# Mixing matrices of a fused adaptive-mixing and FFN kernel: built per tile on Pool instead of by matmuls and copies ahead of the loop

## The chip, the cores and the metric

The kernel runs on one core of a Trainium2 chip. The metric is the device time of one execution in microseconds (us); of several runs the median is given. Engines are named as the profile names them: PE is TensorE, DVE is VectorE, ACT is ScalarE, POOL is GpSimd, SP is SyncE, which issues most of the DMAs here.

## What is computed

Everything is float32. There are 128 samples of 32 channels by 512 features. A small network turns each sample's condition vector into attention weights `att` over K = 8 kernels; the 32x32 channel-mixing matrix of the sample is the weighted sum of the 8 kernels, and so is its bias:

```
h   = gelu(cond @ W0 + b0);  h = gelu(h @ W1 + b1)
att = softmax(h @ W2 + b2)                        # [128, 8]
agg_w = einsum('bk,koi->boi', att, weight)        # [128, 32, 32]
agg_b = att @ bias_k                              # [128, 32]
y   = einsum('boi,bih->boh', agg_w, x) + agg_b[:, :, None]
```

The FFN then works on every row `y` of 512 features: a base product with `W_base` (512x512), a low-rank part (`ax`, 16 columns) whose core is mixed from 8 experts by a softmax of 8 router logits, and the residual:

```
result = y @ W_base.T + b_base
ax = y @ A_w.T;  probs = softmax(y @ router_w.T)
mixed  = sum_e probs[e] * (ax @ cores[e])
out = x + result + 2 * mixed @ B_w.T
```

## The kernel before, in words

A tile is 4 samples by 32 channels, 128 rows of 512 features; there are 32 tiles. Work has two parts: a setup that builds everything the tiles share, and a loop over the tiles. Each engine runs its own hand-written instruction list, and lists are tied by semaphores; an engine works through its list strictly in order, so what stands behind a wait waits too.

**Setup.** PE, ACT and DVE compute `att` in turn (lines 454 to 466 on PE, 604 to 612 on ACT, 753 to 773 on DVE). SP loads `W_base` in four column blocks (`load_wb`, 512-byte pieces), block 0 early, blocks 1 to 3 only behind three SBUF-to-SBUF copies that stack the high and low parts of the kernels into `kwS` (line 256). PE transposes `W_base` block by block (`transposes_w`, line 446); ACT takes the high part (`high_w`, line 588), DVE the low part (`low_w`, printed as line 680 of the helper `low`). The mixing matrices of all 128 samples come from 32 matmuls (line 483) into PSUM; ACT and DVE then copy them, 32 partitions at a time, into `ablk`, which holds one block-diagonal 128x128 matrix for each of the 32 tiles (lines 598 and 747). `ablk` was zeroed before by a memset on DVE (751) and one on POOL (347). The matmuls of line 441 (`keep_busy`) compute nothing that is used. The bias of each sample goes through `aggb_col` and through `bias_rows`, the latter by three DMAs (line 293).

**Loop.** For tile t PE runs: the first half of the product of tile t with the split weights (12 matmuls of line 412, 280 columns wide: 256 of the output and 24 of the low-rank and router part), the core product of tile t-1 (425), the mixing of tile t+2 (`mix`, line 395: `x` tile by `ablk`, which gives `y` transposed), the first 3 matmuls of the second half, the tail of tile t-1 (433), the other 9 of the second half, and a transpose of `z` (421). ACT and DVE split `y` into high and low parts, make the softmax (`small`, `nmax`, `eprob`, `rinv`, `z`) and the sum with `x` (`final`, 725). POOL copies three bias rows for each tile (373), once the tail of tile t-2 has released the buffer; DVE's `low_mT` of the tile (the 16x128 form of line 680) waits for that copy, and the tail waits for `low_mT`.

## Time and profile before

| | us |
|---|---|
| median of 3 runs | 172.63 |
| range of the runs | 171.45 to 172.73 |
| the profiled execution's own time | 173.02 |
| its span, first to last instruction | 171.2 |
| PE busy | 162.7 (95%) |
| DVE busy | 95.2 (56%) |
| ACT busy | 63.0 (37%) |
| POOL busy | 20.4 (12%) |

The page gives busy times over the span and forty slices of it; a slice is 4.28 us. PEclk is the clock that TensorE was granted, in tenths of full speed. PE matmuls are pipelined, so a group's busy time is read from the start of its first to the start of what follows it. A DMA row on SPq or POOL is the time that its issue took, not its landing. An engine's idle time in front of an instruction stands in brackets with what ended it.

### The profile page before, as it was taken

What the parts mean: (1) busy time and instruction counts of PE and PEld (TensorE: products, weight loads), DVE (VectorE), ACT (ScalarE), POOL (GpSimd) and SP (SyncE); (2) the same over time, 40 slices, a digit from 0 to 9 for tenths busy, and PEclk for the clock granted to TensorE, in tenths of its full rate; (3) what the DMA queues carried; (4) which work ended last, traced back from release to release, by engine and by line L of the source; (5) the groups of instructions that cost most, each with busy time, mean ns of one, the idle gap of its engine ahead of it and who ended that gap; (6) DMA issues with size and microseconds to landing.
All of it is one profiled execution on the core that took longest, in us unless ns stands there. A gap on an engine that the chain in (4) does not pass through costs nothing.

```text
span 171.2 us, 3738 instructions
## 1 busy us (share of the span) xinstructions
PE 162.7 (95%) x1288; PEld 158.3 (92%) x1288; DVE 95.2 (56%) x266; ACT 63.0 (37%) x199; POOL 20.4 (12%) x54
## 2 busy tenths in 40 slices
PE   6829999999999999999999999999999999999992
PEld 6717899999999999999999999999999999999991
DVE  4755445655555555555555555555555555555553
ACT  3514845633333333333333333333333333333320
POOL 7970000100000000000000000000000000000000
PEclk9995559999999999999999999999999999999999
DMA  2387000473333533223243333333333331111113
GB/s 54 83 209 246 0 0 16 127 247 123 123 123 84 165 120 119 96 109 112 73 156 106 113 112 123 123 123 123 123 123 123 126 123 61 65 61 61 67 57 128
DMA packets 13659, 18.51 MB, mean 108 GB/s; under 512 B 2822, under 2 KB 5538, under 8 KB 13644
## 3 DMA queue, kind: packets, MB, share of 16 engines
q1 hardware_dynamic: 13324, 18.22, 32.4%
q0 software_dynamic: 320, 0.10, 0.4%
q8 instruction: 8, 0.13, 0.3%
q14 instruction: 7, 0.06, 0.1%
HBM read 9.77 MB, written 8.39 MB: 106 GB/s over the span
## 4 chain that ended last, share of the span: by engine, by line
PE 92%; DVE 2%; DMA 2%; SPq 1%; issue 1%; POOL 0%; DVEq 0%; POOLq 0%
PE pm L412 54%; PE px L395 17%; PE pm L433 4%; PE pz L425 4%; DMA Wb_sb<-in_L_ffn_W_base_dram 2%; PE pz L421 2%; PE pm L446 2%; PE pq L412 1%; PE pq L441 1%; DVE kw_h L755 1%; PE px L441 1%; SPq L256 1%; PE pq L483 1%; PE pm L483 1%; PE pq L395 1%
## 5 line engine op out<-in xcount | busy, mean ns | idle before, releaser
L412 PE MATMUL pm<-WT_h,yT_h 128*128 128x280 f32 (+1 forms) x248 | 76.3, 308 | 0.0
L412 PE MATMUL pm<-WT_h,yT_l 128*128 128x280 f32 (+1 forms) x248 | 71.0, 286 | 0.0
L412 PE MATMUL pm<-WT_l,yT_h 128*128 128x280 f32 (+1 forms) x248 | 70.6, 285 | 0.0
L412 PEld LDWEIGHTS pm<-WT_h,yT_h 128*128 128x128 f32 x248 | 46.7, 188 | 0.4 <-DVE out_sb L725 0.3
L412 PEld LDWEIGHTS pm<-WT_l,yT_h 128*128 128x128 f32 x248 | 46.8, 189 | 0.0
L412 PEld LDWEIGHTS pm<-WT_h,yT_l 128*128 128x128 f32 x248 | 46.6, 188 | 0.0
L395 PE MATMUL px<-ablk,x_sb 128*128 (+1 forms) x248 | 33.8, 281 | 0.0
L691 DVE SCALAR_TENSOR_TENSOR small<-wsum_s,aggb_col,pm 128x24 f32<-128x24 f32 x31 | 7.4, 239 | 45.0 <-PE pm L412 45.0
L395 PEld LDWEIGHTS px<-ablk,x_sb 128*128 128x128 f32 x248 | 30.9, 196 | 0.3 <-issue 0.2
L373 POOL CAST tail_s<-bias_rows 3x128 fp32r (+1 forms) x32 | 9.4, 294 | 141.5 <-PE pm L433 123.6
L584 ACT ACTIVATE tail_s<-pz 96x128 fp32r<-96x128 f32 x31 | 8.5, 274 | 46.8 <-PE pz L425 46.8
L725 DVE TENSOR_TENSOR out_sb<-pm,x_sb 128x512 f32<-128x512 f32 x31 | 21.4, 691 | 4.0 <-PE pm L433 2.4
L680 DVE TENSOR_TENSOR yT_l<-px,yT_h 128x512 fp32r<-128x512 f32 (+1 forms) x32 | 21.1, 664 | 1.7 <-ACT yT_h L569 1.7
L579 ACT ACTIVATE zT<-pz 128x128 f32<-128x128 f32 x31 | 8.6, 277 | 35.0 <-PE pz L421 35.0
L569 ACT ACTIVATE yT_h<-px 128x512 fp32r<-128x512 f32 x31 | 18.5, 597 | 4.8 <-PE px L395 3.5
L703 DVE SCALAR_TENSOR_TENSOR z<-small,rinv,eprob 128x128 f32<-128x128 f32 x32 | 11.3, 352 | 3.3
L433 PE MATMUL pm<-tail_w,tail_s 128*128 128x256 f32 x62 | 12.4, 281 | 0.0
L425 PE MATMUL pz<-zT,core 128*96 128x128 f32 x62 | 11.8, 272 | 0.0
L574 ACT ACTIVATE eprob<-small,nmax 128x8 f32<-128x8 f32 x32 | 9.6, 301 | 3.4 <-DVE nmax L695 2.3
L680 DVE TENSOR_TENSOR tail_s<-pz,tail_s 16x128 fp32r<-16x128 f32 x31 | 8.8, 283 | 2.5 <-ACT tail_s L584 0.3
L433 PEld LDWEIGHTS pm<-tail_w,tail_s 128*128 128x128 f32 x62 | 9.5, 188 | 0.1
L425 PEld LDWEIGHTS pz<-zT,core 128*96 128x96 f32 x62 | 9.0, 162 | 0.0
(125 smaller groups left out, 128.3 us busy)
## 6 DMA issues: line engine op xcount, KB each, us to landing
x_sb<-in_x_dram SPq DMA_DIRECT2D x32, 256.0 KB, 2.8
out_dram<-out_sb SPq DMA_DIRECT2D x31, 256.0 KB, 2.0
Wb_sb<-in_L_ffn_W_base_dram SPq DMA_DIRECT2D x4, 256.0 KB, 3.6
out_dram<-out_sb SPq DMA_DIRECT2D x2, 128.0 KB, 1.8
W_sb<-in_L_cond_W_dram SPq DMA_DIRECT2D x2, 64.0 KB, 2.2
cond_sb<-in_cond_dram SPq DMA_DIRECT2D x1, 64.0 KB, 1.9
kwS<-kw_h SPq DMA_DIRECT2D x2, 32.0 KB
bias_rows<-aggb_hl SPq DMA_DIRECT2D x3, 16.0 KB, 2.9
```

What stands on the lines that cost most here:

```text
L373: pool.tensor_copy(tail_s[BIAS:BIAS + 3, par, :], bias_rows[BIAS:BIAS + 3, bass.ds(m * P, P)]).then_inc(brow_ok, 1)
L395: last = pe.matmul(yT_bank(g, j)[:, k * P:(k + 1) * P], x_sb[:, j, k * P:(k + 1) * P], moving, start=True, stop=True)
L412: last = pe.matmul(pm_of(g, j)[:, half, 0:COLS[half]], s[:, j % YBUFS, k, :], w[:, k, half, 0:COLS[half]], start=(k == 0 and n == 0), stop ...
L425: pe.matmul(pmT(g, j), core3[:], zT[:], start=True, stop=True).then_inc(mT_ps, 1)
L433: pe.matmul(pm_of(g, j)[:, half, 0:OH], tail_s[:, par, :], tail_w[:, half * OH:(half + 1) * OH], start=False, stop=True, skip_group_check= ...
L569: act.activation(yT_h[:, j % YBUFS].rearrange("p c t -> p (c t)"), yT_bank(g, j), ACT.Copy).then_inc(yT_h_ok, 1)
L574: act.activation(eprob[:], small[:, R:SM], ACT.Exp, bias=nmax[:, 0:1], accum_out=esum[:, 0:1]).then_inc(eprob_ok, 1)
L579: act.activation(zT[:], pzT(g, j), ACT.Copy).then_inc(zT_ok, 1)
L584: act.activation(tail_s[0:BIAS, j % 2, :], pmT(g, j), ACT.Copy).then_inc(mT_h_ok, 1)
L680: return dve.tensor_tensor(out_, whole, high.bitcast(F32), ALU.subtract)
L703: dve.scalar_tensor_tensor(out=z[:], in0=small[:, 0:R].unsqueeze(1).to_broadcast([P, E, R]), scalar=rinv[:, 0:1], in1=eprob[:].unsqueeze(2 ...
L725: dve.tensor_tensor(out_sb[:, j, :].rearrange("p (h o) -> p h o", h=2), pm_of(g, j)[:, :, 0:OH], x_sb[:, j, :].rearrange("p (h o) -> p h o ...
```

## The change

The mixing matrices are no longer made all at once in the setup. The kernels are laid out once, replicated over the four samples of a tile (`kwrep`, 128 partitions by 8 kernels by 32), by one broadcast copy on DVE (`kw4`), two transposes on PE and one copy on ACT. The attention weights are laid out per tile as a column (`attcol`, 8 values for each tile and partition) by one float32 matmul against a selection matrix. With these the matrix of a tile is a multiply and sums over the 8 kernels, and a masked broadcast that makes it block diagonal. DVE does it for tile 0 (`term0`, `mixed0`, `ablk`); POOL does it for tiles 1 to 31 in five instructions each (`mixing_matrix`), into a ring of four buffers, four tiles ahead. The split into high and low parts, the stacking DMAs, the 32 matmuls, the copies into `ablk` and its two memsets go. The agreed bias is computed from `attm` and `kbblk` by two matmuls.

`W_base` is loaded in row blocks (2 KB pieces), all four at once behind the first weights, and the first four `x` tiles behind them with no wait. Transposes and the splits of block c now write one quarter of both halves' columns. The row sums of `W_base` are done whole, two on DVE and two on ACT. The loads of `b0`, `b1`, `W2`, `b2` are issued by ACT instead of POOL. The first mixing (`mix(0, 0)`) stands before the transposes of blocks 2 and 3. Loop bodies of PE, ACT, DVE and SP stay as they were, but that `mix` waits for `ablk_ok`.

The core of the diff:

```diff
@@ sync @@
-            load_wb(0)
-            sp.wait_ge(kw_h_ok, 1)
-            stack_kw(0, kw_h)
-            stack_kw(1, kw_h)
-            sp.wait_ge(kw_l_ok, 1)
-            stack_kw(2, kw_l)
-            load_wb(1)
-            load_wb(2)
-            load_wb(3)
-            load_x(0, 0)
-            load_x(0, 1)
...
+            for c in range(O // P):
+                load_wb(c)
+            for j in range(4):
+                load_x(0, j)
@@ gpsimd @@
-            pool.memset(ablk[:, TILES // 2:TILES], 0.0).then_inc(ablk_zero_p, 1)
...
+            def mixing_matrix(g, j):
+                m = tile_of(g, j)
+                flat = term[:].rearrange("p k o -> p (k o)")
+                wait_past(pool, ablk_ok, m - 1)
+                wait_past(pool, brow_ok, m - ABUFS)
+                pool.tensor_tensor(term[:], kwrep[:],
+                                   attcol[:, bass.ds(m, 1), :].rearrange("p t k -> p (t k)").unsqueeze(2)
+                                   .to_broadcast([P, KC, CH]), ALU.mult).then_inc(term_ok, 1)
+                pool.wait_ge(term_ok, m)
+                pool.tensor_tensor(flat[:, 0:4 * CH], flat[:, 0:4 * CH], flat[:, 4 * CH:8 * CH],
+                                   ALU.add).then_inc(half_ok, 1)
+                pool.wait_ge(half_ok, m)
+                pool.tensor_tensor(flat[:, 0:2 * CH], flat[:, 0:2 * CH], flat[:, 2 * CH:4 * CH],
+                                   ALU.add).then_inc(quarter_ok, 1)
+                pool.wait_ge(quarter_ok, m)
+                pool.tensor_tensor(flat[:, 0:CH], flat[:, 0:CH], flat[:, CH:2 * CH], ALU.add).then_inc(mixed_ok, 1)
+                pool.wait_ge(mixed_ok, m)
+                wait_past(pool, yT_ps, m - ABUFS + 1)
+                pool.tensor_tensor(ablk[:, j % ABUFS], term[:, 0:1, :].to_broadcast([P, SPT, CH]),
+                                   bmask[:].unsqueeze(2).to_broadcast([P, SPT, CH]), ALU.mult).then_inc(ablk_ok, 1)
...
+            def step(g, j):
+                if real(*ahead(g, j, ABUFS)):
+                    mixing_matrix(*ahead(g, j, ABUFS))
+                if first(g, j):
+                    pool.wait_ge(rows_back, 16 * 3)
+                if real(*ahead(g, j, ABUFS)):
+                    pool.wait_ge(ablk_ok, tile_of(*ahead(g, j, ABUFS)))
+                bias_rows_of(g, j)
+
+            pool.wait_ge(masks_ok, 2)
+            pool.wait_ge(kwrep_ok, 1)
+            pool.wait_ge(attcol_ok, 1)
+            for j in range(1, ABUFS):
+                mixing_matrix(0, j)
+            run(pool, step)
@@ vector @@
-            dve.tensor_copy(kw_h[:], kw[:]).then_inc(kw_h_ok, 1)
+            dve.tensor_copy(kw4[:], kwn[:].unsqueeze(2).to_broadcast([P, KCH, SPT, CH])).then_inc(kw4_ok, 1)
+            dve.wait_ge(ld_kb, 16)
+            dve.wait_ge(masks_ok, 3)
+            dve.tensor_tensor(kbblk[:], ...)
+            dve.wait_ge(ld_ar, 32)
+            dve.tensor_reduce(wsum_a[:], ar_sb[:], AX_X, ALU.add).then_inc(wsum_a_ok, 1)
             sum_w(0)
...
+            dve.wait_ge(attcol_ok, 1)
+            dve.tensor_tensor(term0[:], kwrep[:], attcol[:, 0, :].unsqueeze(2).to_broadcast([P, KC, CH]),
+                              ALU.mult).then_inc(term0_ok, 1)
+            dve.wait_ge(term0_ok, 1)
+            dve.tensor_reduce(mixed0[:], term0[:].rearrange("p k o -> p o k"), AX_X, ALU.add).then_inc(mixed0_ok, 1)
+            dve.wait_ge(mixed0_ok, 1)
+            dve.tensor_tensor(ablk[:, 0], ...).then_inc(ablk0_ok, 1)
```

What now stands in each list, at three places. First PE, from the second block of `W_base` to the mixing of the first two tiles (line 483 are the matmuls that make the matrices, 395 the mixing). Before:

```order
L446 MATMUL pm<-ident,Wb_sb 128x128 x4
L483 MATMUL pq<-attS,kwS 32x128 x8
L483 MATMUL pm<-attS,kwS 32x128 x8
L441 MATMUL px<-ident 128x128 x4
L483 MATMUL pm<-attS,kwS 32x128 x8
L441 MATMUL px<-ident 128x128 x4
L483 MATMUL pq<-attS,kwS 32x128 x8
L446 MATMUL pm<-ident,Wb_sb 128x128 x8
L492 MATMUL pz<-ident,ar_sb 128x24 x4
L395 MATMUL px<-ablk,x_sb 128x128 x4
L395 MATMUL pq<-ablk,x_sb 128x128 x4
```

And of the change, from its layout matmul (line 495) to the mixing of the second tile (`mix` is line 409, `transposes_w` 461, `keep_busy` 456):

```order
L456 MATMUL pq<-ident 128x128 x5
L495 MATMUL pq<-att_t,sel 128x256
L498 MATMUL pz<-tmask,att_s 32x32
L461 MATMUL pm<-ident,Wb_sb 128x128 x4
L456 MATMUL pq<-ident 128x128 x4
L409 MATMUL px<-ablk,x_sb 128x128 x4
L461 MATMUL pm<-ident,Wb_sb 128x128 x8
L509 MATMUL pz<-ident,wsum_a 128x24
L511 MATMUL pz<-attm,kbblk 128x32
L512 MATMUL pz<-kbblk,attm 32x128
L409 MATMUL pq<-ablk,x_sb 128x128 x4
```

The 32 matmuls and the padding between them are gone, and the first mixing has moved ahead of the last two blocks of `W_base`.

Second DVE, from the copy of `condT` to the low part of the first block. Before:

```order
L753 COPY condT<-pz 128x128
L755 CAST kw_h<-kw 128x64
L680 TENSOR_TENSOR kw_l<-kw,kw_h 128x64
L737 TENSOR_REDUCE wsum_parts<-Wb_sb 128x4
L762 TENSOR_TENSOR clog<-pz,b_bc 128x8
L764 TENSOR_REDUCE cnmax<-clog 128x1
L766 RECIPROCAL crinv<-csum 128x1
```

Of the change, from behind the broadcast copy `kw4` to the first multiply for the matrix of tile 0:

```order
L759 TENSOR_TENSOR kbblk<-kbrep,skmask 32x128
L762 TENSOR_REDUCE wsum_a<-ar_sb 24x1
L742 TENSOR_REDUCE wsum_col<-Wb_sb 128x1
L767 TENSOR_TENSOR clog<-pz,b_bc 128x8
L769 TENSOR_REDUCE cnmax<-clog 128x1
L742 TENSOR_REDUCE wsum_col<-Wb_sb 128x1
L772 RECIPROCAL crinv<-csum 128x1
L774 SCALAR_TENSOR_TENSOR att_t<-cexp,crinv,tmask 128x256
L777 SCALAR_TENSOR_TENSOR att_s<-cexp,crinv,sel 128x32
L684 TENSOR_TENSOR WT_l<-pm,WT_h 128x4x128
L684 TENSOR_TENSOR WT_l<-px,WT_h 128x4x24
L785 TENSOR_TENSOR term<-kwrep,attcol 128x256
```

`kbblk`, which waits for a load of POOL's queue, and the sum of the small weights now stand ahead of `clog`.

Third POOL. Before, its list behind the split of `b_base` was the bias copies alone:

```order
L354 MEMSET core 128x96
L355 MEMSET tail_w 128x512
L357 MEMSET tail_s 32x256
L361 CAST bb_hl<-bb_row 1x512
L363 TENSOR_TENSOR bb_hl<-bb_row,bb_hl 1x512
L373 CAST tail_s<-bias_rows 3x128 x8
```

Now each copy of the first tiles has a matrix in front of it, and the first copy four:

```order
L342 TENSOR_TENSOR bb_hl<-bb_row,bb_hl 1x512
L352 TENSOR_TENSOR term<-kwrep,attcol 128x256
L356 TENSOR_TENSOR term<-term 128x128
L359 TENSOR_TENSOR term<-term 128x64
L362 TENSOR_TENSOR term<-term 128x32
L365 TENSOR_TENSOR ablk<-term,bmask 128x128
```

Four such groups of five stand ahead of the copy for tile 0, and one more ahead of each later copy.

## Rows read from the trace of the kernel before

**Rows 1.** The page: busy times over the span, and granted clock in 40 slices.
```profile
PE 162.7 (95%) x1288; PEld 158.3 (92%) x1288; DVE 95.2 (56%) x266; ACT 63.0 (37%) x199; POOL 20.4 (12%) x54
PEclk9995559999999999999999999999999999999999
```

**Rows 2.** The chain of waits, in order of time: start us, us, what.
```profile
96.57 1.07 PE pm L412 x9
...
101.00 1.07 PE pm L412 x9
```

**Rows 3.** Stretches: length, busy us of each engine, PEclk, DMA share, GB/s.
```profile
9.70:12.10 2.40, 0.00 (x0) 0.00 (x0) 0.45 (x4) 0.24 (x1) 1.44 (x4) 1.00 1.02 244
12.10:13.00 0.90, 0.89 (x4) 0.72 (x4) 0.68 (x1) 0.00 (x0) 0.90 (x1) 0.50 1.16 299
```

**Rows 4.** Timeline of PE, setup and tile 0: start us, us, engine, instruction.
```profile
19.07 1.97 PE L446 MATMUL pm<-ident,Wb_sb 128*128 128x128 f32 x8
...
21.52 2.08 PE L395 MATMUL px<-ablk,x_sb 128*128 128x128 f32 x8
...
23.38 1.92 PE L395 MATMUL pq<-ablk,x_sb 128*128 128x128 f32 x8
...
25.23 0.39 PE L501 MATMUL pz<-kwS,attS 24*128 24x32 f32 x1
...
25.93 0.40 PE L412 MATMUL pm<-WT_h,yT_h 128*128 128x280 f32 x1
...
28.13 1.13 PE L395 MATMUL px<-ablk,x_sb 128*128 128x128 f32 x8
```

**Rows 5.** Timeline of DVE in the setup.
```profile
4.19 2.22 DVE L755 CAST kw_h<-kw 128x64 fp32r<-128x64 f32 x1
...
6.59 0.68 DVE L737 TENSOR_REDUCE wsum_parts<-Wb_sb 128x4 f32<-128x512 f32 x1
...
7.34 0.17 DVE L762 TENSOR_TENSOR clog<-pz,b_bc 128x8 f32<-128x8 f32 x1
...
8.46 0.16 DVE L766 RECIPROCAL crinv<-csum 128x1 f32<-128x1 f32 x1 [0.76 <-ACT cexp L612]
...
9.82 0.16 DVE L776 CAST kb_h<-kb 128x2 fp32r<-128x2 f32 x1
```

**Rows 6.** Timeline of POOL in the setup.
```profile
2.95 0.54 POOL L343 DMA_DIRECT2D W_sb<-in_L_cond_W_dram  x1
...
4.54 1.82 POOL L347 MEMSET ablk<- 128x2048 f32 x1
...
11.05 0.60 POOL L361 CAST bb_hl<-bb_row 1x512 fp32r<-1x512 f32 x1 [0.82 <-DMA bb_row<-in_L_ffn_b_base_dram]
...
11.74 1.27 POOL L363 TENSOR_TENSOR bb_hl<-bb_row,bb_hl 1x512 fp32r<-1x512 f32 x1
```

**Rows 7.** Timeline of ACT in the setup, copies out of PSUM.
```profile
8.33 0.58 ACT L588 ACTIVATE WT_h<-pm 128x512 fp32r<-128x512 f32 x1
...
9.68 0.27 ACT L615 ACTIVATE attS<-pz 24x128 fp32r<-24x128 f32 x1 [0.77 <-PE pz L470]
```

**Rows 8.** The page, DMA issues: count, KB each, median us to landing.
```profile
Wb_sb<-in_L_ffn_W_base_dram SPq DMA_DIRECT2D x4, 256.0 KB, 3.6
...
b_bc<-in_L_cond_b_dram POOLq DMA_DIRECT2D x1, 4.0 KB, 2.9
```

**Rows 9.** Timeline of DVE in tile 1: the first `low_mT`.
```profile
33.13 0.28 DVE L680 TENSOR_TENSOR tail_s<-pz,tail_s 16x128 fp32r<-16x128 f32 x1
```

**Rows 10.** Timeline of one turn of the loop: DVE, then PE, then POOL, then DVE.
```profile
100.61 0.35 DVE L703 SCALAR_TENSOR_TENSOR z<-small,rinv,eprob 128x128 f32<-128x128 f32 x1
...
101.91 0.27 PE L421 MATMUL pz<-ident,z 128*128 128x128 f32 x1
...
101.24 0.29 POOL L373 CAST tail_s<-bias_rows 3x128 fp32r x1 [4.20 <-PE pm L433]
...
104.78 0.16 DVE L700 RECIPROCAL rinv<-esum 128x1 f32<-128x1 f32 x1
```

More of the change, by code:

```diff
@@ L13 @@
 GROUP = 8
-WARM = {"start": 9, "condT": 3, "h1": 2, "h2": 4, "clog": 9, "agg2": 4, "agg3": 4}
+WARM = {"start": 9, "condT": 3, "h1": 1, "h2": 2, "clog": 5, "wide": 4, "ablk": 8}
 def adaln_ffn(nc, x, cond, W0, b0, W1, b1, W2, b2, weight, bias_k, W_base, b_base, A_w, B_w,
@@ L74, in adaln_ffn @@
         crinv = sb("crinv", [P, 1])
-        att = sb("att", [P, KC])
-        att_h = sb("att_h", [P, KC], F32R)
-        att3 = sb("att3", [P, 3, KC])
-        attS = sb("attS", [STACK, P], F32R)
-        kw = sb("kw", [P, KW])
-        kw_h = sb("kw_h", [P, KW], F32R)
-        kw_l = sb("kw_l", [P, KW], F32R)
-        kb = sb("kb", [P, KB])
-        kb_h = sb("kb_h", [P, KB], F32R)
-        kb_l = sb("kb_l", [P, KB], F32R)
-        kwS = sb("kwS", [STACK, CH + 1, CH], F32R)
-        ablk = sb("ablk", [P, TILES, SPT, CH])
-        aggb_hl = sb("aggb_hl", [P, 2, CH], F32R)
+        tmask = sb("tmask", [P, TILES])
+        sel4 = sb("sel4", [P, SPT])
+        sel = sb("sel", [P, SPT, CH])
+        bmask = sb("bmask", [P, SPT])
+        skmask = sb("skmask", [SK, SPT])
+        att_t = sb("att_t", [P, TILES, KC])
+        att_s = sb("att_s", [P, SPT, KC])
+        attcol = sb("attcol", [P, TILES, KC])
+        attm = sb("attm", [SK, TILES])
+        kwn = sb("kwn", [P, KCH, CH])
+        kw4 = sb("kw4", [P, KCH, SPT, CH])
+        kwrep = sb("kwrep", [P, KC, CH])
+        kbrep = sb("kbrep", [SK, CH])
+        kbblk = sb("kbblk", [SK, SPT, CH])
+        term0 = sb("term0", [P, KC, CH])
+        mixed0 = sb("mixed0", [P, CH])
+        term = sb("term", [P, KC, CH])
+        ablk = sb("ablk", [P, ABUFS, SPT, CH])
+        aggb_hl = sb("aggb_hl", [TILES, 2, P], F32R)
         aggb_col = sb("aggb_col", [P, TILES])
@@ L155, in adaln_ffn @@
         ld_ar, ld_bw, ld_bb = sem("ld_ar"), sem("ld_bw"), sem("ld_bb")
-        ld_wb = [sem(f"ld_wb{k}") for k in range(DC)]
+        ld_wb = [sem(f"ld_wb{c}") for c in range(O // P)]
         ld_cores = sem("ld_cores")
@@ L374, in bias_rows_of @@
                                  bias_rows[BIAS:BIAS + 3, bass.ds(m * P, P)]).then_inc(brow_ok, 1)
-            for j in range(GROUP):
-                bias_rows_of(0, j)
-            with pool.Fori(1, GROUPS) as g:
-                for j in range(GROUP):
-                    bias_rows_of(g, j)
+            def step(g, j):
[12 more added lines that the diff above has]
+            run(pool, step)
         @block.tensor
@@ L392, in mix @@
                     wait_past(pe, yT_l_ok, t - 1)
-                moving = ablk[:, bass.ds(t, 1), :, :].rearrange("p t s o -> p (t s o)")
+                if first(g, j):
+                    pe.wait_ge(ablk0_ok, 1)
+                else:
+                    pe.wait_ge(ablk_ok, t)
+                moving = ablk[:, j % ABUFS].rearrange("p s o -> p (s o)")
                 for k in range(DC):
@@ L406, in product @@
                     wait_past(pe, yT_l_ok, tile_of(g, j))
+                if first(g, j):
+                    pe.wait_ge(wT_l_ok, DC // 2 * (half + 1))
                 for k in range(k0, k1):
@@ L458, in _ @@
             pe.matmul(pz[:, P:2 * P], W0_sb[:], condT[:], start=True, stop=True).then_inc(h1_ps, 1)
+            pe.wait_ge(kw4_ok, 1)
+            for c in range(KCH):
+                last = pe.transpose(kwrep_ps[:, c * P:(c + 1) * P], kw4[:, c].rearrange("p s i -> p (s i)"), ident[:])
+            last.then_inc(kwrep_ps_ok, 1)
             keep_busy(WARM["h1"])
@@ L751, in _, with low_w, sum_w @@
-            dve.memset(ablk[:, 0:TILES // 2], 0.0).then_inc(ablk_zero_d, 1)
+            def low_w(c):
+                dve.wait_ge(wT_h_ok, c + 1)
+                cols = slice(c % 2 * P, (c % 2 + 1) * P)
+                low(WT_l[:, :, c // 2, cols], w_banks[c].rearrange("p (k o) -> p k o", k=DC),
+                    WT_h[:, :, c // 2, cols]).then_inc(wT_l_ok, 1)
+            def sum_w(c):
+                dve.wait_ge(ld_wb[c], 16)
+                dve.tensor_reduce(wsum_col[:, c:c + 1], Wb_sb[:, c, :], AX_X, ALU.add).then_inc(wsum_d_ok, 1)
```

263 lines of the change are left out of this document (109 added, 154 removed).

## Prediction, written before the changed kernel was run

> **What bounds the kernel now.** I read the page first. PE is busy 95% of the span, and its granted clock is full but for three of forty slices [rows 1]. The chain of waits says how the loop runs: from a group of nine matmuls (the end of the second half of a product) to the same group one tile later it is 101.00 - 96.57 = 4.43 us [rows 2], all on PE, 31 such turns. Nothing but PE's own work shortens the loop. The rest is the setup: the first matmul of tile 0's product starts at 25.93 [rows 4]. So a change pays by what it takes off these 25.93 us, and costs by what it adds to any turn of 4.43.
>
> The stretches show what the setup loses. From 9.70 to 12.10 PE does nothing while the second block of `W_base` arrives, with the DMA engines full; in the next stretch PE's granted clock is 0.50, which is 1.2 GHz of 2.4 [rows 3], and PEclk reads 5 for three slices [rows 1]. Eight transposes of `W_base` then take 1.97, and one mixing 2.08 and 1.92, where the mixing of tile 2, behind the recovery, takes 1.13 [rows 4].
>
> **The change, part by part.** The sum follows the one chain that must be done before tile 0's product: attention, layout, matrix of tile 0, mixing, product.
>
> *To `clog`.* `clog` ran on DVE at 7.34 [rows 5]. Ahead of it stand now two more instructions, and `kbblk` waits for the third DMA of POOL's list. POOL issued its third at 2.95, and such a broadcast load landed 2.9 after its issue [rows 6, 8]: 5.85. Then `kbblk` (0.28, as the `low_mT` of 128 columns [rows 9]), `wsum_a` and the sum of a block, both 512 wide at 0.68 [rows 5], and some 0.15 between them: 7.65, or 0.3 late. `kw4`, a copy from SBUF to SBUF, replaces `kw_h`. That CAST of 64 columns took 2.22 where `kb_h` took 0.16, and it ended when POOL's memset (4.54 + 1.82 = 6.36) did [rows 5, 6]. POOL's list has that memset no longer, but six DMA issues and three small memsets run through the same time, and PE's transposes of `kw4` now stand ahead of the second matmul of the attention. Bounds are 0 and the 2.06 that `kw_h` lost. I take 0.35, nearer to zero since the long memset is gone. `clog` at 8.0. The loads of `b0` to `b2` issue earlier than before; ACT's four issues end before its first gelu, and cost nothing while that has its 3 us of cover.
>
> *`clog` to `attcol`.* From `clog` to `crinv` it was 1.12, with 0.76 of DVE idle in it [rows 5], which hides the second row sum of 0.68: 9.1. `att_t` is 256 wide; `z`, 128 wide, took 0.35 and a 512-wide row 0.68 [rows 5, 10], so 0.5: 9.8. The layout matmul (float32, 256 columns) I put at 0.65, between one of 0.39 and a mixing of 1.13 [rows 4], with the step to it: 10.5. ACT's copy of 256 columns lies between 0.27 and 0.58 [rows 7]: 0.4, done at 11.0. Transposes and high and low parts of block 0 lie beside this on the other engines.
>
> *Matrix of tile 0.* Three DVE instructions, 256, 256 and 128 wide, at 0.45, 0.45 and 0.3 with 0.1 between: 1.3. POOL starts its first multiply in the same moment. How long the two hold each other no row shows for these forms: 0 at best; at worst one POOL operation each for two of them, 1.2. I take 0.4, since `kb_h` ran in 0.16 in a stretch where POOL was busy 1.44 of 2.40 [rows 3, 5], so not every meeting costs. `mix(0, 0)` at 12.7, where it was at 21.52: 8.8 earlier.
>
> *To the product.* Before, 25.93 - 21.52 = 4.41 for two mixings and three small matmuls at half clock [rows 4]. Now eight transposes come in between. At full clock: two mixings at 1.0 (the row of 1.13 less the overlap at its end), eight transposes at half of 1.97, the small matmuls at 0.7 (25.93 - 25.23): 3.7, with steps 3.9. The high and low parts of tile 0 (0.6 + 0.75) fit into it. Product at 16.6: 9.3 earlier. `W_base` and x no longer wait for anything: blocks landed 3.6 after issue [rows 8], and 1.5 MB ahead of and with the first x tile at the 244 GB/s of [rows 3] is 6.1 us; counted from the block's issue at 2.6 and 2.5 of latency (3.6 less the 1.1 that 256 KB take at that rate) it is 11.2, 1.5 before it is needed.
>
> *The loop.* PE's list is the same in every turn. POOL gets five instructions per tile. The one row of a POOL TENSOR_TENSOR is 1.27 for 512 elements, and a CAST as wide took 0.60, against 0.29 for 128 [rows 6, 10], which makes about 0.19 fixed. So (1.27 - 0.19) / 512 = 2.1 ns an element: 0.73, 0.46, 0.33, 0.26 and 0.46 for 256, 128, 64, 32 and 128 elements, 2.24. Steps between dependent ones are 0.09 (11.74 less 11.65) [rows 6]; five make 2.7 for a matrix, 3.1 with the bias copy of 0.29. A turn is 4.43, so this hides; cover gone, each us above it costs 31. Upper bound, with 0.25 for each of six steps: 4.0.
>
> The Trainium skill ("GPSIMD Engine Reference", section on performance versus the Vector engine) speaks against elementwise work on this engine, about 2.6 cycles an element for two inputs, estimated 2.2 ns; the row gives 2.1 net of the fixed part, and by either the turn stays hidden.
>
> *Start of POOL's chain.* Bias copy 0 now stands behind four matrices: 11.0 + 4 x 2.75 + 0.4 = 22.4 with its step. `low_mT` of tile 0 was at 33.13, which is 7.2 behind the product's start [rows 4, 9]: 23.8 now. Spare 1.4, so a matrix may cost 3.1; at 3.5 it is 1.6 late. I take 0.2 (bounds 0 and 1.8).
>
> **Sum.** 9.3 - 0.2 = 9.1 off an own time of 173.02: 163.9. The median of the runs is 172.63, 0.4 below, so 163.5.
>
> **The rivals.**
> 1. *PE stays or falls cold.* Before, the clock fell behind 2.4 us with nothing on PE [rows 3]. Now PE has gaps of under 1.5 us by my times, while `W_base` lands early; but between 9 and 12.7 it is busy for perhaps 2 us only. At half clock the 3.7 above become about 6.8, and the layout matmul 0.5 more: 3.6 later, 167. Chance 0.17.
> 2. *The setup is late.* `kbrep` lands in a full DMA queue, `kw4` is held as `kw_h` was, POOL's first chain is late: 1 to 3.5 us in sum, 164.8 to 167. For it speaks that DVE's list is one queue and every surprise in it counts. 0.17.
> 3. *POOL and DVE hold each other in the loop.* In the row of `kw_h` a DVE copy waited out a POOL instruction. `z` and `rinv` are the like in the loop. `z` ends at 100.96 and PE takes it at 101.91, 0.95 to spare [rows 10]. POOL's chain starts behind its copy, at 101.55, and by 2.7 ends at 104.3, ahead of `rinv` at 104.78 [rows 10]; only in the first turns, where POOL catches up, do they meet, and one operation (0.73) is under 0.95. If both `rinv` and `z` wait in a third of the turns, 0.5 us each: 5 more, 168.5. 0.08.
> 4. *POOL becomes the bound, and the kernel is slower.* The matrix, its five waits and the copy take over 4.43. Break-even is 4.43 + 9.1 / 31 = 4.72; at 5.0 it is 0.57 x 31 = 17.7 less 9.1: 181. It needs steps of 0.4 between POOL's instructions, above any in the rows; for the waits on a register in the loop I have only the 0.24 from the tail's end at 101.00 to the copy [rows 2, 10]. 0.06.
> 5. *Nothing is pulled forward*, because another wait (x, the low parts, bias rows) ends where the old one did: 171 to 173. No row names one. 0.03.
>
> Rival 3 is a rule of the Trainium skill too ("SBUF — State Buffer", on the shared port pair: an exclusive lock, taken by a VectorE instruction in a 2-port mode or with two SBUF inputs against one of GpSimd, for the whole instruction). The 2.22 us row of `kw_h` agrees with it.
>
> My forecast has the other 0.49. The measurement can tell about 1% (1.7 us) from no change. Faster by over 1%: 0.49 + 0.17 + 0.17 + 0.05 of rival 3 = 0.88; slower: 0.07; the rest 0.05. The range must take rivals 1 and 2 and half of what is beyond: 161.8 (no holds at all, and steps at their lower ends) to 168.
>
> **What will show it.** The first product matmul near 16.6 and turns of 4.43 behind it; PEclk 10 throughout (rival 1: a 5); `clog` near 8.0 (rival 2: at 9 or later); POOL groups of 2.7 per tile and POOL busy near 31 x 2.24 + 10 = 80 us; no `[... <-POOL]` wait in front of PE, and none of over 0.3 in front of `low_mT` or `z`. I am wrong if a turn is longer than 4.43 (rivals 3, 4) or if PE waits for `ablk`.

## The result and the profile after

Four timed runs of the changed kernel have a median of 165.93 us (165.71 to 166.94), four of the kernel before on the same chip 172.04: a ratio of 0.9656, 95% interval 0.9591 to 0.9721. A second set (`again`) gave 164.72 against 171.51, 0.9599 (0.9537 to 0.9661). Forecast were 163.5 and a range of 161.8 to 168. The sign and the range held; the gain was 6.1 and 6.8 us, where 9.1 were summed. The ratios leave out the slower executions of a kernel, over 1.5% above its fastest one, and the execution that the prediction was worked out from is such a one.

The profiled execution took 165.82 with a span of 162.8. Its page, busy times and granted clock, against [rows 1]:

```profile
PE 157.6 (97%) x1252; PEld 154.0 (95%) x1252; DVE 90.5 (56%) x257; ACT 58.6 (36%) x183; POOL 80.3 (49%) x204
...
PEclk9999999999999999999999999999999999999998
```

POOL works four times as long as before, at 80.3 us where 80 was forecast, and the three slices at half clock are gone. The page's costliest groups (out<-in, count | busy us, mean ns of one | idle ahead of them) give POOL's new work and DVE's `z`:

```profile
L352 POOL TENSOR_TENSOR term<-kwrep,attcol 128x256 f32<-128x256 f32 x31 | 19.3, 623 | 8.1 <-POOL tail_s L373 4.0
L356 POOL TENSOR_TENSOR term<-term 128x128 f32<-128x128 f32 x31 | 14.3, 461 | 2.4
L365 POOL TENSOR_TENSOR ablk<-term,bmask 128x128 f32<-128x128 f32 x31 | 12.4, 400 | 3.1 <-POOL term L362 1.3
L707 DVE SCALAR_TENSOR_TENSOR z<-small,rinv,eprob 128x128 f32<-128x128 f32 x32 | 11.6, 361 | 3.2
```

The chain of waits through the loop, in the form of [rows 2]:

```profile
96.92 1.08 PE pm L427 x9
...
101.36 1.08 PE pm L427 x9
```

A turn is 4.44, on PE alone, as before. The timeline of PE in the setup stands against [rows 4]:

```profile
10.29 1.12 PE L495 MATMUL pq<-att_t,sel 128*128 128x256 f32 x2
...
13.59 1.52 PE L409 MATMUL px<-ablk,x_sb 128*128 128x128 f32 x8
...
17.72 0.37 PE L427 MATMUL pm<-WT_h,yT_h 128*128 128x280 f32 x1
...
22.21 0.27 PE L436 MATMUL pz<-ident,z 128*128 128x128 f32 x1
...
156.55 0.27 PE L436 MATMUL px<-ident,z 128*128 128x128 f32 x1
```

The first and the last transpose of `z` in the kernel before:

```profile
30.63 0.27 PE L421 MATMUL pz<-ident,z 128*128 128x128 f32 x1
...
165.02 0.27 PE L421 MATMUL px<-ident,z 128*128 128x128 f32 x1
```

The product starts at 17.72, where it was at 25.93 [rows 4]. From the first transpose of `z` to the last it is 156.55 - 22.21 = 134.34; in the kernel before it was 165.02 - 30.63 = 134.39. So the gain was made ahead of the loop, and the loop neither gained nor lost. DVE's setup, against [rows 5]:

```profile
4.19 0.28 DVE L756 COPY kw<-kwn 128x256 f32<-128x256 f32 x1
...
6.98 0.28 DVE L759 TENSOR_TENSOR kbblk<-kbrep,skmask 32x128 f32<-32x128 f32 x1 [2.50 <-DMA kbrep<-in_L_cond_bias_k_dram]
...
8.37 0.14 DVE L767 TENSOR_TENSOR clog<-pz,b_bc 128x8 f32<-128x8 f32 x1
...
9.41 0.66 DVE L774 SCALAR_TENSOR_TENSOR att_t<-cexp,crinv,tmask 128x256 f32<-128x256 f32 x1
...
11.86 0.43 DVE L785 TENSOR_TENSOR term<-kwrep,attcol 128x256 f32<-128x256 f32 x1 [0.86 <-ACT attcol L624]
12.32 0.60 DVE L788 TENSOR_REDUCE mixed<-term 128x32 f32<-128x256 f32 x1
12.95 0.49 DVE L790 TENSOR_TENSOR ablk<-mixed,bmask 128x128 f32<-128x128 f32 x1
```

`kw4`, for which the prediction set 0.35 aside, was not held (0.28, where `kw_h` took 2.22). The wait of 2.50 for `kbrep` is longer than forecast, and `clog` stands behind it in DVE's list.

The profiled execution is the one with the shortest span and the fullest clock of the four: 162.8 us at a mean granted clock of 0.995. The other three had spans of 163.8, 163.9 and 164.3, all at 0.978. No trace of them was kept; what they may have met is taken up under `no_warm`.

### The profile page after: what moved, and what is told of

Same layout as the page of the kernel before. It is cut to its first block, busy times and chain, and to the rows that moved or that the text cites. A ratio compares the mean times of both kernels' runs of the same rounds, so it can differ in the third digit from the quotient of the medians.

```text
span 162.8 us, 3839 instructions
## 1 busy us (share of the span) xinstructions
PE 157.6 (97%) x1252; PEld 154.0 (95%) x1252; DVE 90.5 (56%) x257; ACT 58.6 (36%) x183; POOL 80.3 (49%) x204
## 4 chain that ended last, share of the span: by engine, by line
PE 96%; DVE 1%; issue 1%; POOL 0%; ACT 0%; DVEq 0%; POOLq 0%; ACTq 0%
PE pm L427 57%; PE px L409 17%; PE pm L448 5%; PE pz L440 4%; PE pq L456 3%; PE pz L436 2%; PE pm L461 2%; PE pq L427 1%; PE pq L409 1%; PE pq L495 1%; PE pz L481 0%; PE pz L473 0%; PE pz L485 0%; PE px L489 0%; DVE out_sb L729 0%
## 5 line engine op out<-in xcount | busy, mean ns | idle before, releaser
L373 POOL CAST tail_s<-bias_rows 3x128 fp32r<-3x128 f32 (+1 forms) x32 | 9.3, 291 | 54.0 <-PE pm L448 53.7
L409 PE MATMUL px<-ablk,x_sb 128*128 128x128 f32 x248 | 33.2, 277 | 0.0
L352 POOL TENSOR_TENSOR term<-kwrep,attcol 128x256 f32<-128x256 f32 x31 | 19.3, 623 | 8.1 <-POOL tail_s L373 4.0
L356 POOL TENSOR_TENSOR term<-term 128x128 f32<-128x128 f32 x31 | 14.3, 461 | 2.4
L365 POOL TENSOR_TENSOR ablk<-term,bmask 128x128 f32<-128x128 f32 x31 | 12.4, 400 | 3.1 <-POOL term L362 1.3
L359 POOL TENSOR_TENSOR term<-term 128x64 f32<-128x64 f32 x31 | 10.0, 322 | 2.4
```

The costliest lines, as they stand in the source:

```text
L352: pool.tensor_tensor(term[:], kwrep[:], attcol[:, bass.ds(m, 1), :].rearrange("p t k -> p (t k)").unsqueeze(2) .to_broadcast([P, KC, CH]), ...
L356: pool.tensor_tensor(flat[:, 0:4 * CH], flat[:, 0:4 * CH], flat[:, 4 * CH:8 * CH], ALU.add).then_inc(half_ok, 1)
L359: pool.tensor_tensor(flat[:, 0:2 * CH], flat[:, 0:2 * CH], flat[:, 2 * CH:4 * CH], ALU.add).then_inc(quarter_ok, 1)
L365: pool.tensor_tensor(ablk[:, j % ABUFS], term[:, 0:1, :].to_broadcast([P, SPT, CH]), bmask[:].unsqueeze(2).to_broadcast([P, SPT, CH]), ALU ...
L409: last = pe.matmul(yT_bank(g, j)[:, k * P:(k + 1) * P], x_sb[:, j, k * P:(k + 1) * P], moving, start=True, stop=True)
```

## The experiments

Each diff is against the changed kernel, unless it says otherwise. "Product" is the start of the first 280-wide matmul; "first z" and "last z" are the transposes of `z` in the first and the last tile.

### The same kernels once more: `again` and `before_again`

No edit. In the prediction all was measured from one execution of the kernel before; the two ask how typical that and the one of the changed kernel were.

> The changed kernel itself, once more, beside the others. Theory A (the loop is PE's own work, and the gain is the setup alone): ratio to the kernel before 0.965, first product matmul near 17.7, loop turns of 4.43. If its granted clock reads 0.978 and not 0.995, PE was slow for some 5 us more than in the profiled execution shown, and the span is about 1 us longer; the trace then tells where. Rival: the clock is a matter of the execution and not of a place, and the longer span comes from a longer turn.

> The kernel before, itself: one more look. Its runs so far come in steps, granted clock 0.96, 0.97 and 0.98 with spans of 171, 169.7 and 168.1 us, and the profile that the prediction was made from was at 0.96. Theory G: the same cold stretch in the setup, shorter by one step, so the first product matmul stands near 24.4 where it stood at 25.93, and the loop is the same. Then the changed kernel is about 7 us earlier at its product than this one, as the medians say, and not 9. Rival: the steps lie in the loop, and the product starts at 25.9 as before.

`again`: 164.72, ratio 0.9599 (0.9537 to 0.9661). `before_again`, one execution: 171.53, span 169.7. PEclk of `before_again`, then three rows of its timeline of PE:

```profile
PEclk9996569999999999999999999999999999999999
```
```profile
24.44 0.40 PE L412 MATMUL pm<-WT_h,yT_h 128*128 128x280 f32 x1
...
29.16 0.27 PE L421 MATMUL pz<-ident,z 128*128 128x128 f32 x1
...
163.53 0.27 PE L421 MATMUL px<-ident,z 128*128 128x128 f32 x1
```

The same kernel starts its product 1.49 earlier than in [rows 4], since fewer slices read 5; its loop is 134.37. Its setup varies by the length of the stretch at the low clock. Against this execution the changed kernel's product (17.35 in `again`) is 7.1 earlier, and its last z (156.08) 7.45. This, and not 9.3, is what the medians show (6.8). The rows of `again` on PE:

```profile
7.39 0.63 PE L461 MATMUL pm<-ident,Wb_sb 128*128 128x128 f32 x4
...
10.23 1.19 PE L495 MATMUL pq<-att_t,sel 128*128 128x256 f32 x2 [1.16 <-DVE att_t L774]
...
11.61 1.12 PE L461 MATMUL pm<-ident,Wb_sb 128*128 128x128 f32 x4
...
13.62 1.13 PE L409 MATMUL px<-ablk,x_sb 128*128 128x128 f32 x8
...
17.35 0.37 PE L427 MATMUL pm<-WT_h,yT_h 128*128 128x280 f32 x1
```

The layout matmul takes 1.19 and four transposes 1.12, where four took 0.63 at 7.39 and eight take about 1.04 later: around 10 to 13 PE runs at half rate here too, behind a wait of 1.16. The wait alone doesn't decide it: `kb_late` below waits 1.40 at the same place and goes on at full rate.

### Which half of the change pays: `late_w` and `before_early_w`

`late_w` issues blocks 1 to 3 of `W_base`, and the `x` tiles behind them, only once the attention has its maximum:

```diff
-            for c in range(O // P):
+            load_wb(0)
+            sp.wait_ge(cnmax_ok, 1)
+            for c in range(1, O // P):
```

`before_early_w` is the kernel before with only the early issue of its four loads:

```diff
+            load_wb(1)
+            load_wb(2)
+            load_wb(3)
 ...
-            load_wb(1)
-            load_wb(2)
-            load_wb(3)
```

> The changed kernel, but blocks 1 to 3 of W_base and the x tiles are issued only behind cnmax (8.7 us, where the kernel before issued its blocks). Theory A: PE finds block 1 at 12.2 instead of 11.6, so little at first; but mixing 0 needs x tile 0 behind three blocks, about 8.7 + 2.5 + 4 x 1.07 = 15.5, so the product starts 2 us later, 2 us of the gain are lost (ratio 0.977), and PE stands for two us, after which its granted clock falls: then 3 us more and ratio about 0.99. Rival B (early loads do nothing, all the gain is the matrices): ratio stays 0.965.

> The kernel before, with all four blocks of W_base issued behind one another at the start, ahead of the stacking copies; nothing else changed. Theory A: PE's 2.4 us of idle at 9.7 go, and with them the half clock from 12 to 26 us: the 13 us of work at half clock shrink by several us, bound then by the copies into ablk on ACT and DVE: 3 to 5 us faster, ratio 0.97 to 0.98. Rival C: the stacking copies now queue behind 1 MB of weights and land 3 us later, PE idles just there, the clock falls all the same, and the ratio is 1.00 to 1.01.

`late_w`: 166.57, ratio 0.9695 (0.9641 to 0.9748); product 19.38. `before_early_w`: 171.62, ratio 0.9997 (0.9945 to 1.005); product 24.35, 0.09 ahead of `before_again`. Block 1 in the chain of waits of `late_w`, then in that of the kernel before (start us, us, what):

```profile
7.97 2.57 DMA Wb_sb<-in_L_ffn_W_base_dram
```
```profile
8.64 3.43 DMA Wb_sb<-in_L_ffn_W_base_dram
```

So `late_w` issues it 0.67 sooner than the kernel before, and has it at 10.54 and not at 12.07. DVE in `late_w`:

```profile
10.56 0.69 DVE L744 TENSOR_REDUCE wsum_col<-Wb_sb 128x1 f32<-128x512 f32 x1 [2.62 <-DMA Wb_sb<-in_L_ffn_W_base_dram]
...
11.35 0.48 DVE L776 SCALAR_TENSOR_TENSOR att_t<-cexp,crinv,tmask 128x256 f32<-128x256 f32 x1
```

and PE behind it, in the same kernel:

```profile
11.98 0.67 PE L497 MATMUL pq<-att_t,sel 128*128 128x256 f32 x2 [2.98 <-DVE att_t L776]
...
14.83 1.94 PE L411 MATMUL px<-ablk,x_sb 128*128 128x128 f32 x8 [0.41 <-DVE ablk L792]
```

The late blocks cost 2.0 at the product, but not at the place where one would look for them (the transposes, or the x tile behind them): the second row sum of `W_base` stands in DVE's list ahead of `crinv` and `att_t`, so the attention waits 2.62 for a weight that it doesn't use. PE then idles 2.98, its clock falls to 0.50 in the stretch from 14 to 16 us, and the mixing takes 1.94 in place of 1.13. Of the 2.0, 1.2 are there when the mixing starts (14.83 against 13.62), and the other 0.8 is its slow run. In the kernel before, the same early loads buy nothing: its small DMAs queue behind them (POOL's load of the small weights took 4.2 to land in `before_early_w`, 2.0 before). PE in `before_early_w`:

```profile
12.64 0.94 PE L483 MATMUL pq<-attS,kwS 24*32 24x128 f32 x8 [1.65 <-DMA kwS<-kw_l]
```

It waits for `kwS`, one of the stacking DMAs that the change removes. So about 2 of the 7 us are the early loads (1.85 in the medians, 2.03 at the product). This is no upper bound, for `late_w` has its blocks sooner than the kernel before had. In the kernel before, with the loads in this order, they can't be had while the stacking DMAs are there; another order or queue for those was not tried. The other 5 (171.51 less 166.57) are all the rest of the change together: the new way to the matrices, the first mixing moved forward, `W_base` in row blocks, and the small loads on ACT. No run parts these.

### The head of the attention: `kb_late` and `tile0_first`

`kb_late` moves `kbblk` and `wsum_a`, which nobody needs before 15 us, behind the matrix of tile 0 and the low part of block 1:

```diff
-            dve.wait_ge(ld_kb, 16)
-            dve.wait_ge(masks_ok, 3)
-            dve.tensor_tensor(kbblk[:], ...).then_inc(kbblk_ok, 1)
-            dve.wait_ge(ld_ar, 32)
-            dve.tensor_reduce(wsum_a[:], ar_sb[:], AX_X, ALU.add).then_inc(wsum_a_ok, 1)
 ...
+            ... (the same statements, behind low_w(1))
```

`tile0_first` does this too, and splits `att_t`, the layout matmul and ACT's copy into tile 0 and the rest, so that the matrix of tile 0 can start on 8 columns; POOL waits for the rest:

```diff
+            for t0, t1 in ((0, 1), (1, TILES)):
+                dve.scalar_tensor_tensor(out=att_t[:, t0:t1], ...).then_inc(att_t_ok, 1)
 ...
+            pe.matmul(pm[1][:, 1, 0:KC], sel[:]..., att_t[:, 0, :], ...).then_inc(attcol_ps_ok, 1)
 ...
+            act.activation(attcol[:, 0, :], pm[1][:, 1, 0:KC], ACT.Copy).then_inc(attcol_ok, 1)
```

> The changed kernel, with kbblk (which waits for POOL's third load until 6.98) and wsum_a moved on DVE from ahead of clog to behind the low part of block 1. Theory A: clog starts when its matmul is through, 7.75 instead of 8.37; the exp table is loaded until 8.33, so the exponential is 0.45 earlier; the product starts 0.4 to 0.6 earlier: ratio 0.962. Rival: the small matmuls behind the transposes of W_base now wait for kbblk, and nothing is gained.

> As the kernel with kbblk and wsum_a moved, and besides tile 0's eight columns of att_t, of the layout matmul and of its copy are made first and by themselves, and the other 248 behind them. Theory A: on the chain of tile 0 stand 0.24 for att_t in place of 0.66, 0.35 for the matmul in place of 1.12 and 0.2 for the copy in place of 0.39; but DVE's low part of block 0 (0.68) stands in front of tile 0's multiply, so about 0.8 is won beside the 0.5 of the move: the product starts near 16.4, ratio 0.957. Rival: x tile 0, landing near 11.5, or POOL's matrix 1 becomes the bound, and the ratio stays at that of the move alone.

> The kernel that makes tile 0's column first, once more with more rounds: in its first profile the product stood at 16.29 (0.5 ahead of the one with the move alone) but the execution ended no earlier, with 0.5 more in two turns of the loop and 1.1 more between the last z transpose and the end. If those were chance, the ratio is 0.955 to 0.957 now; if they belong to it, 0.965 or above.

`kb_late`: 164.07, ratio 0.9564 (0.949 to 0.9637), product 16.83. `tile0_first`: 165.38, 0.9694 (0.9585 to 0.9803), product 16.29; timed once more (`tile0_again`), 164.75, 0.9638 (0.9585 to 0.969), product 15.99. DVE in `kb_late`:

```profile
7.42 0.17 DVE L761 TENSOR_TENSOR clog<-pz,b_bc 128x8 f32<-128x8 f32 x1
...
8.74 1.36 DVE L768 SCALAR_TENSOR_TENSOR att_t<-cexp,crinv,tmask 128x256 f32<-128x256 f32 x1
```

POOL in `kb_late`, at the same time:

```profile
8.56 1.25 POOL L342 TENSOR_TENSOR bb_hl<-bb_row,bb_hl 1x512 fp32r<-1x512 f32 x1
```

and PE in `kb_late`:

```profile
10.25 0.67 PE L495 MATMUL pq<-att_t,sel 128*128 128x256 f32 x2 [1.40 <-DVE att_t L768]
```

`clog` came 0.95 earlier, yet `att_t` ended at 10.10 as against 10.07. It took 1.36; the same instruction took 0.66 in the changed kernel and 0.48 in `late_w`. In `kb_late` it starts 0.18 into POOL's TENSOR_TENSOR of 1.25 on `bb_hl` (8.56 to 9.81), in the changed kernel 0.37 before the end of the same one, and in `late_w` POOL does nothing at that time. The other traces say the same. In the eight profiled executions in which one whole `att_t` starts inside this POOL instruction (the changed kernel twice, `kb_late`, `no_warm`, both gates and both `pool_plus` runs), `att_t` takes anything from 0.60 to 1.36, and ends each time 0.27 to 0.29 behind POOL's end (here 10.10 and 9.81). So POOL holds DVE, by up to 0.88, and an earlier `clog` buys nothing at this place. No run moved `bb_hl` alone, so what that would give is open. The product is still 0.5 earlier than in `again`, because the layout matmul took 0.67 in place of 1.19. `kb_late` has the best ratio of all, but its interval overlaps that of `again`: better than the kernel before, not shown to be better than the changed one.

`tile0_first` reaches the product earliest and does not win. Its turns are 4.44 but for two, of 4.70 and 4.64, and behind its last z it takes 9.25 where `again` takes 8.14. Neither is chance: `tile0_again` has turns of 4.71 and 4.66 at the same two places, and 9.11 at the end. The turn of 4.70, on DVE of `tile0_first`:

```profile
28.09 0.16 DVE L711 RECIPROCAL rinv<-esum 128x1 f32<-128x1 f32 x1
28.78 0.42 DVE L714 SCALAR_TENSOR_TENSOR z<-small,rinv,eprob 128x128 f32<-128x128 f32 x1 [0.53 <-DVE rinv L711]
```

and POOL of the same kernel:

```profile
28.20 0.46 POOL L356 TENSOR_TENSOR term<-term 128x128 f32<-128x128 f32 x1
```

`z` did not start before POOL's instruction had ended, at 28.66. It is done in time for PE, but the sum with `x` stands behind it in DVE's list, and PE's next product waits 0.24 for that. POOL's chain starts 0.5 earlier than in the changed kernel (11.51 against 12.00), the product 1.4 earlier, so POOL was still catching up when the loop ran. The turn of 4.64 has no held `z`; it is not explained.

### How far POOL is from being the bound: `pool_plus1` and `pool_plus4`

One, or four, more multiplies of the same form ahead of each matrix, into a buffer that nobody reads:

```diff
+                pool.tensor_tensor(extra[:, 0], kwrep[:],
+                                   attcol[:, bass.ds(m, 1), :]....to_broadcast([P, KC, CH]), ALU.mult)
```

> The changed kernel with one more multiply of 256 columns (0.62 us, result unused) in POOL's chain of every tile. Theory A: a turn of POOL goes from 2.9 to 3.5, under PE's 4.43, so the loop does not move; the first bias copy comes 2.6 later, at 24.6, where low_mT of tile 0 wants it at 24.7: 0 to 0.3 lost. Ratio 0.965 to 0.968. Rival D (POOL and DVE hold each other): rinv and z meet POOL in most turns and the loop grows by 0.2 to 0.5 a turn, ratio 1.00 or above.

> Four more multiplies of 256 columns (unused) in every chain of POOL. Theory A: POOL's turn is 2.9 + 4 x 0.66 = 5.5, over PE's 4.43, so POOL is the bound: about 28 x 1.1 = 31 us slower than the changed kernel and 10 at the start: 195 to 205, ratio 1.14 to 1.19. It gives the price of rival 4 and the point where it decides. Rival: PE's wait for ablk has four buffers, and the loss stays under 15 us.

`pool_plus1`: 164.38, ratio 0.9607 (0.9515 to 0.9698): nothing lost. `pool_plus4`: 193.06, ratio 1.1325 (1.1197 to 1.1453). Its waits (us in total, times, longest us):

```profile
PE pm L461 <- DVE tail_s L697: 18.1, 25, 3.8
...
PE px L422 <- POOL ablk L378: 1.1, 1, 1.1
```

and the step between, on DVE of the same kernel:

```profile
104.01 0.28 DVE L697 TENSOR_TENSOR tail_s<-pz,tail_s 16x128 fp32r<-16x128 f32 x1 [1.17 <-POOL tail_s L386]
```

A matrix and its copy are 2.87 start to start (22.40 to 25.27 on POOL in the changed kernel). Nothing waits for the added multiplies, and they follow each other at 0.57. One gives 3.3 to 3.4 (measured where POOL is catching up), under the turn of 4.44, and four give 2.87 + 4 x 0.57 = 5.15, above it. POOL's steps in `pool_plus4` were 5.1 to 5.6, and so were most turns; the first was 9.1. PE waits for `tail_s` 25 times, which DVE finishes only once POOL has copied its bias rows (1.17 of wait in the row), and once alone for a matrix: that copy stands in POOL's list behind the matrices, so a late chain of matrices reaches PE by way of it.

### Whether POOL holds z in the loop: `gate_z` and `gate_z2`

These make POOL start its matrix at a chosen moment, by a wait on an event of the tile in flight, behind `nmax` in `gate_z` and behind `eprob` in `gate_z2`:

```diff
+                wait_past(pool, nmax_ok, m - ABUFS + 1)      (gate_z)
+                wait_past(pool, eprob_ok, m - ABUFS + 1)     (gate_z2)
```

> The changed kernel, with POOL's matrix of tile t+4 made to wait for nmax of tile t, so that its multiply runs just as DVE comes to rinv and z in every turn. Nothing waits for POOL itself: its chain ends 1.5 us before low_mT wants the bias copy. Theory D (they hold each other for one instruction): z takes 0.67 in most turns as in the one turn at 25.36, PE has 0.95 to spare, and the loop does not move: ratio 0.965. Theory E (z is held for POOL's whole chain): z ends 2 us late, PE waits 1 us in each of 28 turns, ratio 1.12. Theory F (no holding, the 0.67 was chance): z stays 0.35.

> As the gate on nmax, but POOL's matrix waits for eprob of its turn, 0.45 later, so that the 0.62 us multiply and DVE's z set out at the same moment, 104.5, in every turn. Theory D: whichever comes first holds the other: z is held by up to 0.5 in many turns, z and what follows it end late, the sum with x most of all, and the loop turn grows by 0 to 0.3: ratio 0.96 to 1.00. Theory F (two engines with two SBUF inputs each do not hold each other): z stays at 0.35 and begins 0.1 behind rinv in all turns, ratio 0.96.

`gate_z`: 164.26, ratio 0.9628 (0.9516 to 0.9741), turns of 4.44. `gate_z2`: 168.05, ratio 0.9835 (0.9772 to 0.9897). First the timeline of `gate_z`, POOL and DVE:

```profile
104.06 0.62 POOL L353 TENSOR_TENSOR term<-kwrep,attcol 128x256 f32<-128x256 f32 x1 [1.51 <-DVE nmax L700]
...
104.52 0.35 DVE L708 SCALAR_TENSOR_TENSOR z<-small,rinv,eprob 128x128 f32<-128x128 f32 x1
```

then that of `gate_z2`:

```profile
102.55 0.62 POOL L353 TENSOR_TENSOR term<-kwrep,attcol 128x256 f32<-128x256 f32 x1 [1.89 <-ACT eprob L586]
...
102.57 0.74 DVE L708 SCALAR_TENSOR_TENSOR z<-small,rinv,eprob 128x128 f32<-128x128 f32 x1
```

and of `gate_z2` the group of `z` on the page, then what the weight loads of PE waited for (us in total, times, longest us):

```profile
L708 DVE SCALAR_TENSOR_TENSOR z<-small,rinv,eprob 128x128 f32<-128x128 f32 x32 | 19.9, 622 | 3.3
```
```profile
PEld pm L428 <- DVE out_sb L730: 2.2, 10, 0.3
```

In `gate_z` the two overlap by 0.17 at most, and `z` keeps its 0.35 in all 32 tiles. In `gate_z2` they start together, here 0.02 apart, and `z` takes 0.74; it is held in 27 of 32 tiles, and its mean is 622 ns where `gate_z` has 351. The time from first z to last grows from 134.23 to 138.44, turns of 4.48 to 4.77 among them, and the medians differ by 3.8. The path to PE is the one seen in `tile0_first`: the sum with `x` (`out_sb`) stands behind `z` on DVE, and the next product waits for it, in `gate_z` never. POOL's later bias copy is not the cause, since neither PE nor DVE's `low_mT` waits for it in `gate_z2`. So the hold of the prediction's rival 3 exists and costs, with the same POOL work, 4.2 us in this kernel once the phases fall badly.

How long a hold lasts can be read from all traces of the changed kernel and its variants. `z` starts inside a POOL instruction 107 times. In 106 of them it ends 0.14 or 0.15 behind that instruction's end, or takes its plain 0.35 where that ends no sooner; in the last one (`pool_plus4`) it ends later still. So a `z` that starts in the last 0.2 of a POOL instruction loses nothing. In `gate_z` it starts 0.45 to 0.56 into one of 0.62, and so comes out free. In the changed kernel the phases seldom fall badly: `z` has a mean of 361, and its one held `z` is this, beside a POOL multiply that starts at 25.27:

```profile
25.36 0.67 DVE L707 SCALAR_TENSOR_TENSOR z<-small,rinv,eprob 128x128 f32<-128x128 f32 x1
```

### What the fillers keep warm: `no_warm`

The filler transposes of `ident`, whose results nobody reads, are left out at two places, ahead of the layout matmul and ahead of tile 0's mixing:

```diff
-WARM = {"start": 9, "condT": 3, "h1": 1, "h2": 2, "clog": 5, "wide": 4, "ablk": 8}
+WARM = {"start": 9, "condT": 3, "h1": 1, "h2": 2, "clog": 0, "wide": 0, "ablk": 8}
```

> The changed kernel without the nine PE transposes that compute nothing (five ahead of the layout matmul, four ahead of the first mixing). If these keep PE's clock up: PE is idle for 1.9 and 1.7 us, its granted clock falls to 0.50 near 12, and mixings, transposes and the first product take double: product 3 us later, ratio 0.98. Rival: the loads of work around them are enough, nothing changes: ratio 0.96.

165.69, ratio 0.9721 (0.9648 to 0.9795). Its PEclk, and PE:

```profile
PEclk9975999999999999999999999999999999999999
```
```profile
13.28 2.05 PE L409 MATMUL px<-ablk,x_sb 128*128 128x128 f32 x8 [0.89 <-DVE ablk L790]
```

A slice reads 5, the mixing takes 2.05 against 1.13 and the eight transposes 1.82 against 1.04. The product starts at 18.68, 1.3 later than in `again`; from the mixing to the product it is 5.40 where `again` has 3.73, so the low clock costs 1.7, and the mixing began 0.34 earlier, since `kbrep` landed sooner and `att_t` was held less. So the prediction's rival 1 is a real state of this setup, and it was worth 1.3 to 1.7 here, less than the 3.6 that it was priced at, because the low clock ends before the second mixing.

The medians alone wouldn't show it: 165.69 lies between the two sets of the changed kernel, 164.72 and 165.93. Three executions of `no_warm` have clocks of 0.978 or 0.979 and spans of 163.6 to 163.8, and the three of the changed kernel without a trace have 0.978 and 163.8 to 164.3. So the changed kernel, fillers and all, probably met the same stretch in three of the four executions of its first set. That is read from the mean clock and the span alone; where in these executions the clock was low, no trace shows.

## Why the prediction was right, and where its sum was not

The mechanism held: the gain is made on the way to the first product, and POOL's 31 matrices hide behind PE's turns. The sum of 9.1 was 2.3 to 3.0 us too large, and the measured 165.93 lies inside the price of rival 2 (164.8 to 167) and nearer to that of rival 1 (167) than to the forecast of 163.5. Parts of both rivals took place: a stretch at half rate, and a late `kbrep`. That the time fell in the range owes something to the room left for them.

For the first set the 3.0 come out as follows: 1.1 from a later product (steps 2 to 6), 1.3 from the end (step 11), 1.0 since the execution that it was measured from was that much above the median of its kernel in this set (step 1); against them, 0.2 for POOL's start that was not spent (step 7), and 0.2 on the way from the product to the first `z` (4.49, where it was 4.70), which was in no term.

1. **The time it was measured from.** The product at 25.93 came from one execution. In the second one it was at 24.44, with the same loop. 1.5 us of the 9.3 were not the change's to take. The median of the runs beside that execution was only 0.4 lower, and the forecast took no more than this into account; the low-clock stretch in [rows 1] and [rows 3] was itself the thing that varied.
2. **`clog` at 8.0.** It was 8.37. `kbrep` held `kbblk` until 6.98, where its landing was put at 5.85. Such a broadcast load took 2.9 in [rows 8]; this one took 4.0, while the blocks of `W_base` were on their way. `late_w`, which holds three of the four blocks and the `x` tiles back, parts the two: there it landed in 3.2, and `kbblk` ran at 6.17. So 0.8 of the 1.1 are the early loads' own doing, and they are the first condition of rival 2. `kw4` was not held, and its 0.35 was not needed.
3. **`att_t` at 9.8.** Done at 10.07, with the DVE work of 0.66 where 0.5 was taken; up to 1.36 in `kb_late`. The hold by POOL's split of `b_base` was in no term of the sum. It was 0.18 here, against the 0.48 of `late_w`, where nothing held it.
4. **Layout matmul 0.65.** It took 1.12 and 1.19, and 0.67 where PE ran at full rate (`kb_late`, `late_w`). The mixing began at 13.59, where 12.7 was forecast. PE ran at half rate here in the changed kernel's two traces, which is rival 1 in part.
5. **Matrix of tile 0, 1.7 with its hold.** 11.86 to 13.44 is 1.58; the term held, and so did a hold in it: the last of the three took 0.49, and 0.29 in `tile0_first`.
6. **To the product, 3.9.** It was 4.13 and, in `again`, 3.73. Steps 2 to 6 together: 1.1 late, 17.72 against 16.6.
7. **POOL's matrix 2.75, first bias copy at 22.4.** Start to start 2.43 without the copy (14.59 to 17.02); the copy ran at 21.97, and the first turn was on time: the 0.2 put down for it was not spent. The operations of 256, 128, 64 and 32 elements took 0.62, 0.46, 0.32 and 0.25 against forecasts of 0.73, 0.46, 0.33 and 0.26. The fixed part of 0.19 that was read from two CASTs fits the three additions. The two instructions with a broadcast operand were shorter than it gives, the multiply (0.62) and the mask (0.40 for 0.46).
8. **Turns of 4.43.** 4.44. By the Trainium skill ("GPSIMD Engine Reference", "Performance versus the Vector engine") an element of a two-input operation takes GpSimd about 2.6 cycles, an estimated 2.2 ns, so 256 of them an estimated 0.56; the row has 0.62, fixed part and all. `pool_plus1` adds such a multiply to every turn without loss, so the difference doesn't matter here.
9. **Rival 3, POOL and DVE hold each other.** Its place was right, and so was why it stays away: POOL's chain ends before `rinv`. `gate_z2` shows what it costs when this is not so. The Trainium skill ("SBUF — State Buffer", "SBUF: two separate sides") tells of an exclusive lock on a shared pair of ports: of a VectorE instruction with two SBUF inputs and a GpSimd one that reads SBUF, the first to start has it for the whole instruction, and the other is blocked. The rows of `gate_z2` and `tile0_first` agree (0.74 for 0.35; a `z` that starts at 28.78, behind POOL's end at 28.66, and not at 28.36), and so do the fixed distances of 0.14 for `z` and 0.27 to 0.29 for `att_t` behind POOL's end. They are shorter than the instructions themselves (0.35 and 0.48), so some of a blocked one's time passes while it is blocked. The row of `gate_z` decides nothing, since `z` would end 0.18 behind POOL in any case.
10. **Rivals 4 and 5.** At 2.87, and 0.57 for each multiply more, POOL's chain would pass the turn of 4.44 with the third: (4.44 - 2.87) / 0.57 = 2.8. The runs bracket this, with no loss at one and the bound on POOL at four. Rival 5 is excluded by the product's start.
11. **Not in any step: the end.** From the last z to the kernel's own time it was 8.0 in both executions of the kernel before; in the changed one 8.14 (`again`) and 9.27 (the first profile), 8.15 in `late_w`, in `kb_late` and `gate_z` 8.42 and 8.45, in `pool_plus1` 9.48. Up to 1.3 us of gain vanished there, and it differed between two executions of the same kernel. The traces say where it isn't: DVE's last instruction starts 3.07 to 3.09 behind the last z in all fourteen profiled executions. In the first profile and in `pool_plus1` the excess lies outside the profiled span: the own time is 3.02 and 3.25 longer than the span, where it was 1.82 in the kernel before. In `tile0_first` and `tile0_again` it lies inside it, behind the last `out_sb`: the span ends 7.40 and 7.30 behind the last z, where it is 6.2 in the others. Why is open; no experiment touched it.
